# Products of zeros between the stages of a vision tower, and the last stage's weights and first layer moved ahead

## The edit

`still`, a tile of 128 x 216 zeros, is now made at the start. `keep_clock(pe, bank, n)` multiplies it by the identity `n` times into a PSUM bank that nothing reads: two products after a norm's mean, four after its variance, two after a projection, an mlp and a routing's transposes, and five in a routing ahead of the wait for VectorE's choice. In the last stage the weights get their tiles ahead of the mamba stage and are loaded at its end; the first layer's products go into the routing's block, behind the router's and ahead of the zeros, and its gelus as well, into banks of their own; the spread shares and the output's bias come first in the block behind, and each hidden chunk's products for both output chunks follow as it is weighted.

```diff
--- before.py
+++ after.py
@@ -40,6 +40,9 @@
 
 GROUPS = 2
 SLOTS = 3
+STILL = 216
+WHILE_ROUTED = 5
+WHILE_SQUARED, WHILE_NORMED, WHILE_ADDED = 2, 4, 2
 
 
 STATES_PER_UNIT = 2
@@ -109,6 +112,11 @@
 
 
         held = {}
+        still = sb(ctx, "still", [128, STILL])
+
+        def keep_clock(pe, bank, n):
+            for _ in range(n):
+                pe.matmul(ps[:, bank, :STILL], ident[:, :], still[:, :], start=True, stop=True)
 
         def loaded(group):
             return S("loaded_" + group)
@@ -141,11 +149,13 @@
                             last = pe.matmul(ps[:CP, 0, :T], ones_mean[:CP, :CP], src[:, k, :T],
                                              start=k == 0, stop=k == KC - 1)
                         last.then_inc(mean_ready.sem, 1)
+                        keep_clock(pe, 7, WHILE_SQUARED)
                         pe.wait_ge(squared.sem, squared.at(1))
                         for k in range(KC):
                             last = pe.matmul(ps[:CP, 1, :T], ones_mean[:CP, :CP], sq[:, k, :],
                                              start=k == 0, stop=k == KC - 1)
                         last.then_inc(var_ready.sem, 1)
+                        keep_clock(pe, 7, WHILE_NORMED)
 
                     @block.vector
                     def _(dve):
@@ -595,6 +605,7 @@
                                 last = pe.matmul(ps[:CP, KC * c + m, :width], w[:, k, m * CP:(m + 1) * CP],
                                                  src[:, k, c * width:(c + 1) * width], start=k == 0, stop=k == n_k - 1)
                             last.then_inc(projected.sem, 1)
+                    keep_clock(pe, 7, WHILE_ADDED)
 
                 @block.vector
                 def _(dve):
@@ -666,6 +677,7 @@
 
                     @block.gpsimd
                     def _(pool):
+                        pool.memset(still[:, :], 0.0)
                         pool.memset(ones_mean[:, :], 1.0 / C).then_inc(constants_set.sem, 1)
                         pool.memset(eps[:, 0:1], LN_EPS).then_inc(constants_set.sem, 1)
                         pool.memset(eps[:, 1:2], TOK_EPS).then_inc(constants_set.sem, 1)
@@ -780,7 +792,7 @@
 
 
 
-        def route(name, group, top_n, logits, balance, comb_t, stacked=None):
+        def route(name, group, top_n, logits, balance, comb_t, stacked=None, pe_beside=None, act_beside=None):
             tiles = NT
             pad = 8 - top_n
             with ExitStack() as st:
@@ -802,6 +814,9 @@
                     def _(pe):
                         pe.wait_ge(loaded(group).sem, loaded(group).total)
                         logits(pe, made)
+                        if pe_beside:
+                            pe_beside(pe)
+                        keep_clock(pe, 7, WHILE_ROUTED)
                         pe.wait_ge(combined.sem, combined.at(1))
                         for i in range(tiles):
                             col = i * TW
@@ -820,6 +836,8 @@
                         else:
                             act.wait_ge(scored.sem, scored.at(1))
                             act.activation(sc[:, :, :], sc[:, :, :], ACT.Exp).then_inc(scored.sem, 1)
+                        if act_beside:
+                            act_beside(act)
 
                     @block.vector
                     def _(dve):
@@ -1024,6 +1042,7 @@
                                                      hs[g][:, m, first:first + width(tokens)], start=j == 0, stop=j == len(todo) - 1,
                                                      skip_group_check=len(terms) > 1)
                             last.then_inc(summed.sem, 1)
+                        keep_clock(pe, 3, WHILE_ADDED)
 
                     @block.scalar
                     def _(act):
@@ -1182,9 +1201,8 @@
 
 
 
-        def l3_ffn():
-            R = 64
-            with ExitStack() as st:
+        def l3_ffn_weights(st):
+                R = 64
                 we = sb(st, "e_w", [CP, KC, R])
                 be = sb(st, "e_b", [R, 1])
                 ws = sb(st, "sw_w", [R, E8])
@@ -1194,6 +1212,17 @@
                 w2 = sb(st, "f3_w2", [128, 4, C])
                 b2 = sb(st, "f3_b2", [E8, C])
                 pick = sb(st, "f3_pick", [E8, E8, R])
+                fw = sb(st, "final_w", [CP, KC])
+                held["l3_ffn"] = we, be, ws, bs, w1, b1, w2, b2, pick
+                held["final_w"] = fw
+                held["last_loads"] = ((we[:, :, :], a["e_w"]), (be[:, :], a["e_b"]), (ws[:, :], a["sw_w"]),
+                    (bs[:, :], a["sw_b"]), (w1[:, :, :], a["f3_w1"]), (b1[:, :], a["f3_b1"]),
+                    (w2[:, :, :], a["f3_w2"]), (b2[:, :], a["f3_b2"]))
+
+        def l3_ffn():
+            R = 64
+            we, be, ws, bs, w1, b1, w2, b2, pick = held["l3_ffn"]
+            with ExitStack() as st:
                 enc = sb(st, "enc", [R, T])
                 comb_t = sb(st, "f3_comb_t", [E8, T])
                 g = sb(st, "f3_g", [128, 4, T])
@@ -1201,10 +1230,7 @@
                 encoded = S("encoded")
                 def beside(pool):
                     pool.tensor_copy(pick[:, :, :], bc(ident[:E8, :E8].unsqueeze(2), [E8, E8, R]))
-                loads = (("ffn3", ((we[:, :, :], a["e_w"]), (be[:, :], a["e_b"]), (ws[:, :], a["sw_w"]),
-                    (bs[:, :], a["sw_b"]), (w1[:, :, :], a["f3_w1"]), (b1[:, :], a["f3_b1"]),
-                    (w2[:, :, :], a["f3_w2"]), (b2[:, :], a["f3_b2"]))),)
-                layer_norm(h, xn, "ln9", loads=loads, also_pool=beside)
+                layer_norm(h, xn, "ln9", also_pool=beside)
                 with nc.Block() as block:
                     @block.tensor
                     def _(pe):
@@ -1225,43 +1251,44 @@
                         pe.matmul(ps[:TW, 0, 8 * i:8 * i + 8], enc[:, TW * i:TW * (i + 1)], ws[:, :], start=True, stop=False)
                         last = pe.matmul(ps[:TW, 0, 8 * i:8 * i + 8], ones_row[:, :TW], bs[:, :], start=False, stop=True)
                     last.then_inc(made.sem, 1)
-                route("r3", "ffn3", 1, logits, None, comb_t)
-
-                hidden, gelued, weighted, summed, added = (S("f3_hidden"), S("f3_gelued"), S("f3_weighted"),
-                                                           S("f3_summed"), S("f3_added"))
+                hidden, gelued, placed, weighted, summed, added = (S("f3_hidden"), S("f3_gelued"), S("f3_placed"), S("f3_weighted"),
+                                                                   S("f3_summed"), S("f3_added"))
                 picks = pick[:, :, :].rearrange("p (c e) r -> p c (e r)", e=2)
+
+                def hide(pe):
+                    for m in range(4):
+                        for k in range(KC):
+                            last = pe.matmul(ps[:, 2 + m, :T], w1[:, k, m * 128:(m + 1) * 128], xn[:, k, :],
+                                             start=k == 0, stop=k == KC - 1)
+                        last.then_inc(hidden.sem, 1)
+
+                def gelus(act):
+                    for m in range(4):
+                        act.wait_ge(hidden.sem, hidden.at(m + 1))
+                        act.activation(g[:, m, :], ps[:, 2 + m, :T], ACT.Gelu, bias=b1[:, m:m + 1]).then_inc(gelued.sem, 1)
+
+                route("r3", "ffn3", 1, logits, None, comb_t, pe_beside=hide, act_beside=gelus)
                 with nc.Block() as block:
                     @block.tensor
                     def _(pe):
                         for m in range(4):
-                            if m >= 2:
-                                pe.wait_ge(weighted.sem, weighted.at(m - 1))
-                            for k in range(KC):
-                                pe.matmul(ps[:, m % 2, :T], w1[:, k, m * 128:(m + 1) * 128], xn[:, k, :],
-                                          start=k == 0, stop=k == KC - 1)
-                            pe.matmul(ps[:, 2 + m % 2, :T], picks[:, m, :], comb_t[:, :],
-                                      start=True, stop=True).then_inc(hidden.sem, 1)
-                        pe.wait_ge(weighted.sem, weighted.at(4))
+                            pe.matmul(ps[:, m, :T], picks[:, m, :], comb_t[:, :], start=True, stop=True).then_inc(placed.sem, 1)
                         for mo in range(KC):
-                            for m in range(4):
-                                pe.matmul(ps[:CP, 4 + mo, :T], w2[:, m, mo * CP:(mo + 1) * CP], hid[:, m, :], start=m == 0, stop=False)
-                            last = pe.matmul(ps[:CP, 4 + mo, :T], b2[:, mo * CP:(mo + 1) * CP], comb_t[:, :], start=False, stop=True)
+                            pe.matmul(ps[:CP, 4 + mo, :T], b2[:, mo * CP:(mo + 1) * CP], comb_t[:, :], start=True, stop=False)
+                        for m in range(4):
+                            pe.wait_ge(weighted.sem, weighted.at(m + 1))
+                            for mo in range(KC):
+                                last = pe.matmul(ps[:CP, 4 + mo, :T], w2[:, m, mo * CP:(mo + 1) * CP], hid[:, m, :], start=False, stop=m == 3)
```

(25 more changed lines are left out.)

## The computation

```python
def _layernorm(x, axis=-1, eps=1e-05):
    m = jnp.mean(x, axis=axis, keepdims=True)
    v = jnp.var(x, axis=axis, keepdims=True)
    return (x - m) / jnp.sqrt(v + eps)

h = _L0_tok_ref(x, ...)                     # patches -> 36 tokens of 192
h = h + _L0_attn_ref(_layernorm(h), ...)    # 12 heads of 64, top 75% of the keys
h = h + _L0_ffn_ref(_layernorm(h), ...)     # 8 routed experts (top 2) and a shared one
h = h + _L1_attn_ref(_layernorm(h), ...)    # local attention
h = h + _L1_ffn_ref(_layernorm(h), ...)     # gelu mlp, 768 hidden
h = h + _L2_attn_ref(_layernorm(h), ...)    # causal attention with rope
h = h + _L2_ffn_ref(_layernorm(h), ...)     # norm, attention, norm, gelu mlp
h = h + _L3_attn_ref(_layernorm(h), ...)    # 16 mamba layers and an rms norm
h = h + _L3_ffn_ref(_layernorm(h), ...)     # below

def _L3_ffn_ref(x, enc_w, enc_b, sw_w, sw_b, w1, b1, w2, b2):
    x_enc = xt @ enc_w + enc_b                                   # R = 64
    route_prob = jax.nn.softmax(x_enc @ sw_w + sw_b, axis=-1)    # E = 8
    route_prob_max = jnp.max(route_prob, axis=-1)
    routes = jnp.argmax(route_prob, axis=-1)
    onehot = jax.nn.one_hot(routes, E, dtype=xt.dtype)
    h = jnp.einsum('td,edr->ter', xt, w1) + b1[None]
    h = jax.nn.gelu(h, approximate=False)
    h = h * onehot[..., None]
    out = jnp.einsum('ter,erd->td', h, w2) + onehot @ b2
    return out * route_prob_max[:, None]
```

## The kernel as it stood

| | us |
|---|---|
| time, median of 3 runs (lowest to highest) | 942.72 (941.81 to 943.29) |
| profiled execution, its own time | 939.89 |
| profiled execution, span of the slowest core (all cores) | 938.1 (931.3 to 938.1) |
| busy in the span: PE, DVE, ACT, POOL | 756.2, 697.9, 553.7, 400.9 |

### Its profile

One profiled execution on the slowest core, in us unless ns is written; L12 is line 12 of the kernel. 1 busy time (PEld: TensorE's weight loads), 2 busy tenths in 40 slices (PEclk: granted clock), 3 DMA queues, 4 the chain that ended last, 5 costly groups with the idle time before them and its releaser, 6 DMA issues. The chain is left out here.

```text
span 938.1 us, 17513 instructions; the slowest of 8 cores (931.3 to 938.1 us)
## 1 busy us (share of the span) xinstructions
PE 756.2 (81%) x5642; PEld 646.5 (69%) x5642; DVE 697.9 (74%) x1709; ACT 553.7 (59%) x1722; POOL 400.9 (43%) x410
## 2 busy tenths in 40 slices
PE   4745876866859888888888898888888888888856
PEld 3644766755848777777777777777777777777745
DVE  2362322523037999999999999999999999999931
ACT  3142223123346777787777877778767787777721
POOL 1000000010005665666655666656666666556630
PEclk8856866765656999999999999999999999999985
DMA  8404203600000022020220201202012021000010
GB/s 183 98 1 118 71 3 89 182 1 0 1 1 1 1 62 62 1 61 2 62 62 1 61 10 53 62 2 61 25 38 62 1 63 38 24 2 1 1 37 5
DMA packets 17843, 37.70 MB, mean 40 GB/s; under 512 B 4471, under 2 KB 11920, under 8 KB 17528
## 3 DMA queue, kind: packets, MB, share of 16 engines
q1 hardware_dynamic: 17752, 36.59, 14.3%
HBM read 36.47 MB, written 0.11 MB: 39 GB/s over the span
## 5 line engine op out<-in xcount | busy, mean ns | idle before, releaser
L1765 POOL TENSOR_TENSOR m_hid<-m_hid,m_rows 128x432 f32<-128x432 f32 x256 | 280.8, 1102 | 249.8 <-DVE m_hid L1778 162.2
L1778 DVE TENSOR_TENSOR_SCAN m_hid<-m_decay,ps 128x432 f32<-128x432 f32 x256 | 261.0, 1040 | 2.0 <-ACT m_decay L1739 1.2
L1799 PE MATMUL ps<-m_hid,ident 128*128 128x216 f32 x1024 | 243.8, 366 | 2.3 <-POOL m_hid L1765 2.2
L1714 ACT ACTIVATE m_decay<-m_dt,m_a_neg 128x70 f32<-128x70 f32 x768 | 193.8, 340 | 8.7 <-DVE m_dt L1661 8.7
L1799 PEld LDWEIGHTS ps<-m_hid,ident 128*128 128x128 f32 x1024 | 175.7, 193 | 4.1 <-POOL m_hid L1765 3.8
L1756 DVE TENSOR_TENSOR ps<-m_dtu,ps 128x432 f32<-128x432 f32 x256 | 149.0, 605 | 4.4
L1727 POOL TENSOR_TENSOR m_exponent<-m_dt,m_a_neg 128x432 f32<-128x432 f32 x128 | 118.0, 922 | 0.0
L1686 PEld LDWEIGHTS ps<-m_parts,m_pick 96*128 96x128 bf16 x1024 | 50.4, 99 | 73.3 <-issue 70.4
L1686 PE MATMUL ps<-m_parts,m_pick 96*128 96x72 bf16 x1024 | 65.3, 197 | 41.6 <-ACT m_rows L1699 26.1
L1739 ACT ACTIVATE m_decay<-m_exponent 128x420 f32<-128x420 f32 x128 | 69.3, 542 | 32.2 <-POOL m_exponent L1727 32.2
L267 POOL MEMSET at_v<- 72x408 f32 x3 | 1.3, 435 | 145.3 <-POOLq L126 145.3
(11 more groups left out here) (282 smaller groups left out, 1205.0 us busy)
## 6 DMA issues: line engine op xcount, KB each, us to landing
m_w_in<-in_m_w_in SPq DMA_DIRECT2D x16, 576.0 KB
m_w_scan<-in_m_w_scan SPq DMA_DIRECT2D x16, 313.5 KB
m_w_mid<-in_m_w_mid SPq DMA_DIRECT2D x16, 223.5 KB
m_diag_d<-in_m_diag_d SPq DMA_DIRECT2D x16, 192.0 KB
moe_w<-in_moe_w SPq DMA_DIRECT2D x2, 1344.0 KB, 10.8
f_w<-in_f_w SPq DMA_DIRECT2D x4, 576.0 KB, 7.8
m_w_dt<-in_m_w_dt SPq DMA_DIRECT2D x16, 73.5 KB
f_w<-in_f_w SPq DMA_DIRECT2D x2, 384.0 KB
```

Of the source, the lines that this page charges most:

```text
L1714: last = act.activation(images(decay[:, s % 2, n, j, :])[:, :, 1:], images(dt[:, s % 2, j, :])[:, :, 1:], ACT.Exp, scale=a_neg[:, slot(s), ...
L1765: pool.tensor_tensor(mine, mine, spread(rows[:, s % 2, unit, :]), ALU.mult).then_inc(sem["pool_read"], 1)
L1778: dve.tensor_tensor_scan(unit_of(hid, s, unit).rearrange("p n j t -> p (n j t)"), unit_of(decay, s, unit).rearrange("p n j t -> p (n j t)" ...
L1799: last = pe.matmul(ps[:, Y_BANK, :JW], ident[:, :], hid[:, s % 2, n, :, :].rearrange("p j t -> p (j t)"), start=False, stop=unit == SUM_OR ...
```

## On the chip

Change in run time: -2.8%.

The changed kernel takes 915.99 us against 942.26 us in the same runs: the ratio is 0.9716, with a 95% interval from 0.9696 to 0.9735, or some 26 us less. The forecast was 930 us with a range from 919 to 941, so the direction was right and the size was less than half of what came. One of the four executions of the changed kernel took 927.64 us, with the cores of one die at a lower granted clock than in the others; the ratios here leave such executions out.

The account below looks back on a forecast made before the run. Outside the mamba stage the prediction took a serial chain on a TensorE often at half clock as the bound. From 942.7 us it took 8 for the early stages and 5 for the last, giving 929.7; predicted 930, range 919 to 941.

Parts of the forecast that it names:

- the clock bounds these stages, and zeros bring it up: Outside the mamba stage: a serial chain, TensorE often at half clock; denser work brings the clock up during most norms.
- the size of what a fast start is worth: Projections or mlps after norms: 1 to 4 us gained in each of about four stages, 8 us net.
- where the zeros cost: Norms at half clock: zeros lengthen the waits behind mean and variance by about 0.6 and 1.6 us.
- the last stage: Last stage: weights, moved first-layer pairs and full clock, less later transposes, gain 5 us net.
- 2 us from the weights: Last stage: of the 3.62 us wait after the variance, about 2 are the load's; part goes to the zeros.
- 5.2 from the first layer's four pairs: Last stage: four first-layer pairs, about 1.3 us each, leave the stretch behind the routing.
- some 4: Last stage, behind the routing: what is left, including two second-layer groups of 2.23, halves at full clock, gaining some 4 us.
- transposes later by 2.5 to 7 us: Last stage's routing: the pairs with five zeros take 4.6 to 9 us against a 2.05 us wait, delaying the transposes.
- The mamba stage: The stage from 260 to 903 us stays as it is.
- The rival with its 952 us: Clock stays 0.50 through norms and routing; zeros add 2.2 us per slow norm, about 952 us; chance of slower 0.08.

## Afterwards

### Why the prediction had the direction and missed the size

**The main cause.** Most of the gain is TensorE's clock outside the mamba layers, and the largest single part of it lies in the two gelu mlps. With all the zero products and the old last stage the kernel took 922.4 us beside 941.3. With zeros only in the projection and norm ahead of each mlp it took 933.2, and in its trace the mlps fell from 12.4 to 7.8 us and from 20.0 to 13.5 us: 11.1 us. With all of the zeros taken out and the last stage's rebuilding left in, it took 933.2 us, the mlps were at 12.5 and 20.4 us again, and the whole stretch ahead of the last stage took 884.5 us, as before. By the medians over the cores, the traces before and after differ by 14.9 us ahead of the last stage and by 8.8 in it: 7.5 that the rebuilding gives at half clock, and 1.3 that the zeros add.

**Step that held: the clock bounds these stages, and zeros bring it up.** The forecast said that outside the mamba stage the products lie on the chain at half clock and that denser work would bring the clock up during most norms. It did so: the mlps' products start at full clock, at a granted clock of 1.00 in the windows. On the slowest core of the changed kernel the clock is 1.00 for the 15 us from 225 to 240 us, the second mlp, where the slowest core of the one before had 0.50 from 235 to 250. The Trainium skill, TensorE: Matmul & The Clock Gate, "What's actually happening", says that the throttled clock is the default and that activity releases it. By that rule the trace agrees in the norms: with at most 0.3 us of idle time between products and zeros the clock rose from 0.50 to 1.00 within the norm. But activity alone did not soon release it in the second mlp before the change, whose first layer kept TensorE busy for 11.6 us at half clock on one core; the measurement decides.

**Step that failed first: the size of what a fast start is worth.** The forecast gave 1 to 4 us to each of about four stages, 8 us net. The traces have six (differences of the medians over the cores before they were rounded): 1.6, 2.2, 1.0 and 1.9 us in the q, k, v products of the four attentions, 4.6 and 6.5 us in the two mlps; with 1.7 us in the two norms that follow each other, 19.5 together. Three projections cost 1.0, 1.0 and 1.2 us. A fourth one, that of the first attention, took 1.3 us more (5.45 to 6.77), but this is not the price of its zeros: it took 6.7 in the kernel that has zeros only ahead of the mlps, and 5.8 in the one that has all of them and the old last stage. 14.9 us are left. The attentions stay inside 1 to 4 us: the clock rose within their q, k, v products already before, where groups of four records went from 1.17 to 0.65 us, so that a fast start saves only the part ahead of that. The error is the mlps, 11.1 us where I had at most 8 for both and counted on less. The trace of the kernel before said so: the window from 245 to 250 us, which begins 10 us after the first product of the second mlp, is busy throughout at a clock of 0.50. At such a clock a first layer of 11.6 us can lose half.

**Step that failed in place: where the zeros cost.** I charged them to the waits inside a slow norm, 2.2 us if it stays slow. In the norm ahead of the first mlp that is not seen: it took 5.7 us before and after, since the clock rose in its last part. In the last norm, where the clock rose only behind the variance's products, the encoder starts 1.3 us later than without zeros (6.4 instead of 5.1 us after the mean). A cost that I had not counted lies in the wait between a projection and the norm behind it, where two zeros at half clock (1.65 us) are longer than the gap of 0.70: 2.9 us became 3.9, twice, and 3.4 became 4.6, in the projections that are reached at half clock.

**Step that failed second: the last stage.** I forecast 5 us and 8.8 us came. The terms were 2 us from the weights, of which part goes to the zeros, 5.2 from the first layer's four pairs, some 4 from full clock behind them, and transposes later by 2.5 to 7 us; a net of 5 takes that delay near its upper end. The transposes came 3.0 us later (6.4 instead of 3.4 us after the router's first product), and from them to the store 16.6 us became 6.0, that is 10.6 less, where I had 9.2. The encoder starts 0.6 us and the router behind it another 0.5 us earlier.

I had also tied "some 4" to full clock. The kernel with the rebuilding alone gained 7.5 us with a clock of 0.50 through the whole stage on its slowest core. 1.9 of that are the wait for the weights that is gone (encoder 5.1 instead of 7.0 us after the norm's mean). The first layer's four pairs, 1.3 us each, leave the part behind the transposes, and hold the transposes up by only 1.9 us, since they fill the 2 us for which TensorE waited for VectorE's choice. From the transposes to the store 16.6 us became 9.15, that is 7.5 us less, more than the four pairs' 5.2. So a net of 3.3 us for the first layer, 1.9 for the weights, and about 2.3 that remain for the new order of the rest, which was not in my sum at all. No run takes the order apart; the timeline shows that the second layer no longer waits for a last gelu and weighting, and that the spread shares of all four chunks take 2.25 us in one piece at half clock, where they were four pieces of 0.84. The zeros then add 1.3 us (21.5 to 20.2): they hold back the encoder by 1.3 us and the transposes behind the router by 1.1, and at the higher clock give back 0.5 ahead of the router and 3.2 behind the transposes.

**Steps that held: the rest.** The mamba stage took 642.1 us in both. The rival with its 952 us, a clock that stays down through the norms and makes the zeros a pure cost, was shown wrong by the windows of 1.00 and by the 922.4 us with all the zeros and the old last stage. The first layer beside the routing delayed the transposes, with five zeros behind it, by 3.0 us, within the forecast's 2.5 to 7.

### What to carry to other kernels

Where TensorE is at half clock in a window in which it is busy all the time, the whole busy time of the stage is at stake and not its first microseconds: read the clock through the longest dense stage before pricing a change to it, and size each stage from its own rows. Work that nobody reads may fill a wait on another engine, but it has to fit into the gap at the clock that it meets: here two zeros fitted behind an mlp at full clock (0.89 us in a gap of 1.00) and cost 1 us behind a projection at half clock (1.65 us in a gap of 0.70). When products are moved out of a serial tail into a wait, count also the waits that they had caused in it: the part of the rebuilding's gain that the moved products do not explain, 2.3 of 7.5 us, was a third of it here. And look at every core: in the changed kernel a late fall of the clock cost 3 us on some cores and not on others.

### What the runs showed of the hardware

- The same first layer (48 records) took 11.63 us on one core with 2.6 us of idle time ahead of it, and 6.15 us with zeros ahead of it: TensorE stayed at half clock (0.50 in each window of 5 us from 235 to 250 us) although it was busy without a break, and how long differed between cores. On another core of the same execution the first layer took 8.69 us:

```profile
233.02 8.69 PE L1013 MATMUL ps<-n,f_w 96*128 96x144 f32 x48 [2.59 <-PEq L126]
```

- A busy TensorE also fell back. In the changed kernel's last stage it ran the first layer's 16 records and five zero products without a gap, and the windows show the clock go from full to half and up again:

```profile
896.00:898.00 2.00, 1.65 (x11) 0.82 0.00 0
898.00:900.00 2.00, 2.00 (x11) 0.50 0.00 0
900.00:902.00 2.00, 2.00 (x9) 0.50 0.00 0
902.00:904.00 2.00, 2.00 (x7) 0.50 0.00 0
904.00:906.00 2.00, 1.70 (x10) 0.97 0.00 0
```

  Ahead of the fall lay the encoder and the router's small products with idle time between them. This was the slowest core; on the other seven the clock was back at full by the last zeros, and the stage took 20.0 to 20.5 us instead of 23.3.

- The same fall came in the second mlp of the changed kernel on three of the eight cores, although TensorE was busy without a break and had started it at full clock: on core 2 the windows show 1.00 up to 230 us, 0.50 from 232 to 236 and 1.00 again from 238. On these cores the mlp took 16.6 us instead of 13.5. With zeros only ahead of the two mlps no core had it. Why the clock rises late or falls in some dense stretches and not in others was not settled.
